# A two-layer kernel whose mixture rounds, early maxima and last head's splits are placed anew

**Profile.** The page is one execution under the profiler, slowest core; times in us unless marked ns, Lnnn a source line. Parts: engine busy times, 40 slices in busy tenths (PEclk is TensorE's granted clock), DMA queues, the critical chain, the costliest instruction groups (busy, mean ns, idle before and its releaser), DMA issues. The chain is left out here.

```text
span 1098.5 us, 17194 instructions; the slowest of 8 cores (1091.2 to 1098.5 us)
## 1 busy us (share of the span) xinstructions
PE 954.8 (87%) x5806; PEld 415.5 (38%) x5806; DVE 803.0 (73%) x1389; ACT 681.6 (62%) x1170; POOL 562.0 (51%) x621
## 2 busy tenths in 40 slices
PE   5989899899899998999999999889967688888846
PEld 2434333333343333333333344343423245555522
DVE  4696678787878788888877555676357859888456
ACT  5856466666666666666666764455545268788923
POOL 4988433433533344334343464554634268787933
PEclk9999999999999999999999999999989779999967
DMA  8400100000000001000000000000000000000000
GB/s 237 131 1 1 30 1 1 9 21 1 1 21 10 1 1 30 1 1 1 1 1 1 1 1 1 1 1 1 1 1 1 0 1 2 1 1 1 2 0 10
DMA packets 20006, 14.57 MB, mean 13 GB/s; under 512 B 5040, under 2 KB 17232, under 8 KB 19920
## 3 DMA queue, kind: packets, MB, share of 16 engines
q1 hardware_dynamic: 19920, 13.48, 4.6%
HBM read 10.06 MB, written 0.26 MB: 9 GB/s over the span
## 5 line engine op out<-in xcount | busy, mean ns | idle before, releaser
L745 POOL TENSOR_TENSOR HL<-H,HH 128x512 f16<-128x512 f32 x256 | 301.0, 1178 | 377.4 <-ACT HH L715 375.0
L1595 DVE TENSOR_REDUCE MX<-PS 128x2 f32<-128x1024 f32 x128 | 155.8, 1217 | 13.6 <-PE PS L1577 13.6
L715 ACT CAST HH<-H 128x512 f16<-128x512 f32 x256 | 156.7, 612 | 14.3 <-DVE H L811 14.1
L708 ACT ACTIVATE SG<-PS 128x512 f32<-128x512 f32 x150 | 89.5, 597 | 110.2 <-PE PS L354 109.6
L1588 ACT ACTIVATE P<-PS 128x1024 f32<-128x1024 f32 x128 | 131.2, 1025 | 40.5 <-PE PS L1571 39.6
L803 DVE SCALAR_TENSOR_TENSOR SG<-SG,PS 128x512 f32<-128x512 f32 x150 | 102.8, 685 | 66.8 <-ACT SG L708 65.3
L1411 POOL TENSOR_TENSOR PL<-P,PH 128x512 f16<-128x512 f32 x112 | 133.5, 1217 | 35.0 <-ACT PH L1389 33.6
L811 DVE SCALAR_TENSOR_TENSOR H<-SG,PS 128x512 f32<-128x512 f32 x106 | 72.5, 684 | 94.1 <-PE PS L354 66.8
L705 ACT ACTIVATE SG<-PS 128x512 f32<-128x512 f32 x106 | 63.0, 594 | 79.6 <-PE PS L354 79.1
L815 DVE TENSOR_TENSOR H<-SG,PS 128x512 f32<-128x512 f32 x150 | 103.0, 687 | 5.2
L352 PE MATMUL PS<-XTH,WG 128*128 128x512 f16 x256 | 99.0, 387 | 8.3 <-issue 3.9
(11 more groups left out here) (255 smaller groups left out, 1872.8 us busy)
## 6 DMA issues: line engine op xcount, KB each, us to landing
WST<-in_L_ffn_Wg SPq DMA_DIRECT2D x8, 256.0 KB, 5.4
WST<-in_L_ffn_Wu SPq DMA_DIRECT2D x8, 256.0 KB, 5.6
WST<-in_L_ffn_Wd SPq DMA_DIRECT2D x8, 256.0 KB, 6.8
KR<-KQ SPq DMA_DIRECT2D x48, 32.0 KB, 1.9
QA<-KQ SPq DMA_DIRECT2D x48, 32.0 KB, 1.9
X<-in_L_attn_x SPq DMA_DIRECT2D x4, 256.0 KB, 7.5
RMD<-in_L_ffn_down_proj SPq DMA_DIRECT2D x1, 512.0 KB, 8.3
RWQ<-in_L_attn_Wq SPq DMA_DIRECT2D x1, 256.0 KB, 4.2
```

The lines of the kernel that those rows point to most:

```text
L708: nc.scalar.activation(SG[:, n % 2, :], PS[:, ffn_bank(n, 0), :], ACT.Tanh, scale=0.5)\
L715: nc.scalar.copy(HH[:, m % 4, :], H32[:, m % 4, :]).then_inc(s["hi"], 1)
L745: nc.gpsimd.tensor_tensor(HL[:, m % 4, :], H32[:, m % 4, :], HH[:, m % 4, :], ALU.subtract).then_inc(s["h"], 1)
L1595: nc.vector.reduce_max(MX0[:, u % 2, i, 2 * pair:2 * pair + 2], PS[:, M0_BANK:M0_BANK + 2, :], AX.X)\
```

**Starting point.**

| | before |
|---|---|
| median of 3 runs | 1101.35 us (1101.33 to 1112.54) |
| profiled execution: its own time, span of its slowest core | 1100.5 us, 1098.5 us |
| busy share TensorE, VectorE, ScalarE, GpSimd | 87%, 73%, 62%, 51% |
| granted clock by core | 0.960 to 0.970 |

**Task.**

```python
x = L0_attn_x                                   # (2, 2048, 128)
x = x + 0.5 * L0_ffn(layernorm(x))              # 8 experts of 128 -> 512 -> 128, all of them, summed
x = x + L0_attn(layernorm(x))                   # 16 heads of 8, keys of the same residue mod 4
x = x + 0.5 * L0_ffn(layernorm(x))
x = x + 0.5 * L1_ffn(x_normed)                  # "mixture": 16 experts of 64, top 2 of a router
x = x + L1_attn(layernorm(x))                   # 8 heads of 64, one key/value head, all 2048 keys
x = x + 0.5 * L1_ffn(x_normed)
# L1_ffn: logits = x @ router; w = softmax(top2); gate = min(gate, 7); up = clip(up, -7, 7)
#         out = sum_e w_e * (((up + 1) * gate * sigmoid(1.702 * gate)) @ down_e + b_e)
```

**Change tried.** The mixture's rounds of groups 0 to 2 (kind "moe", to round 34) are given one to a step, without a stop at round 20; rounds 21 to 42 are gone through once more for group 3 alone (kind "back"), behind the FFN. Heads 0 to 3 have their maxima of the first three key groups taken early: 27 in the steps that close the FFN, 6 in rounds 21 to 23, 15 in rounds 32 to 42. The spare banks that group 3's rounds alternated with are no longer used by them, since the maxima have two of the three. A transpose of a normed group waits for each tile, not for all four. In attention's last head VectorE makes both fp16 parts of every third step, where it was every eighth.

```diff
         def norm_transpose(pe, p, g, bank):
-            norm_xn_wait(pe, p, g)
...
             for i in range(TG):
+                pe.wait_ge(chain(p).sem["xn"], nf(p, g) * TG + i + 1)
                 last = nc.tensor.transpose(PS[:, bank, i * P:(i + 1) * P], chain(p).xn[:, i, :], ID32[:, :])
...
-        halves = [(r, half) for r in range(-3, NG * PAIRS + 12) for half in range(2)]
-        ROUTE_LAST = halves.index(((NG - 1) * PAIRS - 3, 0))
-        moe_at, done_halves = {}, 0
-        for n in range(MOE_N, 400):
-            if n <= NORM_N - 32:
-                upto = min(2 * (n + 1 - MOE_N), ROUTE_LAST - 16)
-            elif n <= NORM_N:
-                upto = min(2 * (n + 1 - MOE_N), ROUTE_LAST)
-            else:
-                upto = min(done_halves + 2 + 2 * (done_halves < ROUTE_LAST), len(halves))
-            if upto > done_halves:
-                moe_at[n], done_halves = halves[done_halves:upto], upto
-        MOE_ALONE = min(r for n in moe_at for r, half in moe_at[n] if n > FFN_N + CF["evac"] and half == 0)
+        MOE_ALONE = NG * PAIRS
+        order_at, n = {}, MOE_N
+        EARLY = 4
+        query_r = (3 * PAIRS + 3, 3 * PAIRS + 4, 3 * PAIRS + 5, 3 * PAIRS + 7)
+        early = list(range(EARLY * (NG - 1) * TG))
+        for r in range(-3, 3 * PAIRS + 11):
+            if r == 3 * PAIRS - 11:
+                n = max(n, (NG + 3) * FSTEPS + CF["lo"] + 1)
+            give(n, ("moe", r, 0), ("moe", r, 1))
+            if r in query_r:
+                give(n, ("query", query_r.index(r), 0))
+            n += 1
+        n = FFN_N + 1
+        while n <= FFN_N + CF["lo"]:
+            give(n, *[("max", p, 0) for p in early[:3]])
+            n, early = n + 1, early[3:]
+        for r in range(3 * PAIRS - 3, NG * PAIRS + 11):
+            give(n, ("back", r, 0), ("back", r, 1))
+            some = 2 if r < 3 * PAIRS else 1 if r >= NG * PAIRS else 0
+            if r > NG * PAIRS + 6:
+                some = 2 if r < NG * PAIRS + 10 else len(early)
+            give(n, *[("max", p, 0) for p in early[:some]])
+            n, early = n + 1, early[some:]
...
-        FIRST, SECOND = (0, NG), (NG, NG + 1)
+        MOE_SPAN = dict(moe=(0, NG - 1), back=(NG - 1, NG))
+        SECOND = (NG, NG + 1)
...
-        EARLY = 2
-        early_q = {(28 + u, 1): u for u in range(EARLY)}
-        early_count = {(35, 0): 2, (35, 1): 2, (36, 0): 2, (36, 1): 2, (38, 1): 4, (39, 1): 4, (40, 1): 3, (41, 1): 3,
-                       (42, 1): 2}
...
-        def on_act(st):
-            return st % 8 != 7
+        def on_act(step):
+            return step % 8 != 7 if step < (HEADS - 1) * USTEPS else step % 3 != 2
```

More of the change, by code:

```diff
@@ L316, in norm_apply @@
                                         m.rs[:, i:i + 1], ALU.subtract, ALU.mult).then_inc(m.sem["xn"], 1)
-        def norm_xn_wait(v, p, g):
-            v.wait_ge(chain(p).sem["xn"], (nf(p, g) + 1) * TG)
         def norm_transpose(pe, p, g, bank):
-            norm_xn_wait(pe, p, g)
             if nf(p, g):
@@ L508, in program, with give, work @@
         MOE_N = closing_at[NG - 1] + A0["lo"] + 1
-        NORM_N = FFN_N + CF["lo"]
-        halves = [(r, half) for r in range(-3, NG * PAIRS + 12) for half in range(2)]
-        ROUTE_LAST = halves.index(((NG - 1) * PAIRS - 3, 0))
-        moe_at, done_halves = {}, 0
-        for n in range(MOE_N, 400):
-            if n <= NORM_N - 32:
-                upto = min(2 * (n + 1 - MOE_N), ROUTE_LAST - 16)
-            elif n <= NORM_N:
-                upto = min(2 * (n + 1 - MOE_N), ROUTE_LAST)
-            else:
-                upto = min(done_halves + 2 + 2 * (done_halves < ROUTE_LAST), len(halves))
-            if upto > done_halves:
-                moe_at[n], done_halves = halves[done_halves:upto], upto
-        N_STEPS = max(moe_at) + 1
-        MOE_ALONE = min(r for n in moe_at for r, half in moe_at[n] if n > FFN_N + CF["evac"] and half == 0)
+        MOE_ALONE = NG * PAIRS
+        order_at, n = {}, MOE_N
+        def give(n, *items):
+            order_at.setdefault(n, []).extend(items)
+        EARLY = 4
[19 more added lines that the diff above has]
+            n, early = n + 1, early[some:]
+        N_STEPS = n
+        def work(n):
+            return order_at.get(n, ())
         def ffn_at(n):
@@ L663, in layer0_pe @@
                     att0_project_pe(pe, sa, PROJECT_N.index(n))
[L664 to L674, removed]
+                for kind, x, half in work(n):
+                    if kind == "max":
+                        maximum_pe(pe, att_s[1], *early_list[x])
+                    elif kind == "query":
+                        normed(pe, 4, 0)
+                        claim_c(pe, att_s[1]["qlo"], x + 1)
+                        query_pe(pe, att_s[1], x, C_BANK)
+                    else:
+                        if (kind, x, half) == ("moe", -3, 0):
+                            normed(pe, 2, NG - 1)
+                        moe_pe(pe, moe_s, x, half, MOE_SPAN[kind], kv_s)
         def layer0_act(a, s, sa):
@@ L730, in layer0_act @@
                     norm_scale(a, 2, g)
[L731 to L734, removed]
+                for kind, x, half in work(n):
+                    if kind == "query":
+                        query_act(a, att_s[1], x, C_BANK)
+                    elif kind != "max":
+                        moe_act(a, moe_s, x, half, MOE_SPAN[kind], kv_s)
         def layer0_pool(pool, s, sa):
@@ L767, in layer0_pool @@
                         expert_lo(pool, nc.gpsimd, e, a)
-                if n in moe_at:
-                    for r, half in moe_at[n]:
-                        moe_pool(pool, moe_s, r, half, FIRST)
+                for kind, x, half in work(n):
+                    if kind in MOE_SPAN:
+                        moe_pool(pool, moe_s, x, half, MOE_SPAN[kind])
                 if n == MOE_N + 2:
@@ L839, in layer0_dve @@
                     norm_stats(v, 2, g)
[L840 to L852, removed]
+                if n == MOE_N:
+                    normed(v, 2, NG - 1)
+                if n == MOE_N + 6:
+                    nc.vector.memset(KB[64:96, :], 0.0).then_inc(c["one"], 1)
+                if n == MOE_N + 10:
+                    v.wait_ge(c["one"], 3)
+                    nc.vector.memset(KB[64:65, :], MSC).then_inc(c["one"], 1)
+                for kind, x, half in work(n):
+                    if kind == "query":
+                        query_dve(v, att_s[1], x, C_BANK)
+                    elif kind == "max":
+                        maximum_dve(v, att_s[1], *early_list[x])
+                    else:
+                        moe_dve(v, moe_s, x, half, MOE_SPAN[kind], kv_s)
         HI_LAG = 4
@@ L1212, in query_at, with by_dve_of @@
             return uu + 2 if EARLY <= uu + 2 < HEADS else None
-        def on_act(st):
-            return st % 8 != 7
+        def on_act(step):
+            return step % 8 != 7 if step < (HEADS - 1) * USTEPS else step % 3 != 2
+        def by_dve_of(step):
+            return step + 1 - by_act_of(step)
         def by_act_of(step):
-            return 7 * (step // 8) + min(step % 8 + 1, 7)
+            return sum(on_act(t) for t in range(step + 1))
         def att1_ready(eng):
@@ L1246, in maximum_pe @@
             kc, i = divmod(pos, TG)
+            if t == 0:
+                pe.wait_ge(ffn_s["prod"], FFN_N)
             if pos == 0:
                 pe.wait_ge(s["qlo"], u + 1)
+            if i == 0:
+                pe.wait_ge(kv_s["free"], 2 * kc + 1)
             if t >= 2:
@@ L1260, in maximum_dve @@
                 .then_inc(s["mx"], 1)
[L1262 to L1284, removed]
         def att1_pe(pe, s):
@@ L1314, in att1_pe @@
                     if n >= 2:
-                        if on_act((n - 2) % USTEPS):
+                        if on_act(n - 2):
                             pe.wait_ge(s["pha"], by_act_of(n - 2))
@@ L1326, in att1_pe @@
                     step = n - AVLAG
-                    if on_act(vst):
+                    if on_act(step):
                         pe.wait_ge(s["plp"], by_act_of(step))
                     else:
-                        pe.wait_ge(s["plv"], step // 8 + 1)
+                        pe.wait_ge(s["plv"], by_dve_of(step))
                     if vst == 0 and vu:
@@ L1378, in att1_act @@
                     if n >= 4:
-                        if on_act((n - 4) % USTEPS):
+                        if on_act(n - 4):
                             a.wait_ge(s["plp"], by_act_of(n - 4))
                         else:
-                            a.wait_ge(s["plv"], (n - 4) // 8 + 1)
+                            a.wait_ge(s["plv"], by_dve_of(n - 4))
                     nc.scalar.activation(P32[:, st % 4, :], PS[:, S_BANK + st % 2, :], ACT.Exp,
                                          scale=SCALE1).then_inc(s["p32"], 1)
-                    if on_act(st):
+                    if on_act(n):
                         if n >= RP:
@@ L1424, in att1_dve @@
```

(6 more changed lines are left out.)

**Predicted.** The prediction took TensorE to bound the end of the layer-0 FFN, with nothing full behind it. Its terms, 14 + 8 - 19 - 2 - 5 - 2 = -6 us, gave 1095 us, range 1082 to 1107.

**After the run.** New time over old: 1.006, so slower.

The changed kernel takes 1109.3 us (median of 20 runs, lowest 1107.0), the kernel before 1101.2 us (20 runs). The ratio is 1.006, 95% interval 1.004 to 1.0081: slower, by about 7 us. The ratios here compare undisturbed runs; a program on 8 cores also has executions in which some cores get a lower clock and which take 1% longer or more. The profiled execution took 1107.0 us, its slowest core 1105.2 us (1098.5 before).

A forecast was written before the change was run, and what follows sets the result against it.

The forecast's parts named there:

- The moved rounds cost +14 us under the FFN: Last 14 FFN steps: about 60 wide matmuls at 0.20 us each and small ones, charged in full on TensorE, +14 us.
- full, therefore charged by its matmuls: End of the layer-0 FFN: TensorE has no idle time, so moved work is charged 0.20 us per wide matmul.
- 27 maxima make the closing 8 us longer: FFN's closing, 10 us before: 27 maxima at 0.68 us of VectorE fill it with 18.4 us, +8 us.
- -19 us behind the norm: Closed FFN to attention's first scores: 57 us for 76 with group 3 alone in the back rounds, -19 us.
- The fear that the back rounds would keep their 3.2 us: Behind the FFN: routing latency and half clock keep 3.2 us a round, saving only about 4 us of the 19.
- that rival's 1110 us: Back rounds staying at 3.2 us each would end slower, near 1110 us; no chance of its own given.
- Transposes that start with their first tile, -2 us: Transposes of a normed group start with their first tile, saving 2 us.
- 24 steps without a maximum, -5 us: Attention: 24 steps lose their maximum, saving 0.2 to 0.26 us each, -5 us.
- Last head in thirds, -2 us: Attention's last head: second exponentials on ScalarE fall from 7/8 to 2/3 of steps, 16 x 0.21 x 0.65 us, -2 us.

**Why the prediction was wrong.**

I forecast 1095 us (1082 to 1107) from six terms that came to -6 us; the kernel took 1109.3, 1.006 times before. The forecast had the direction wrong.

The main cause of the loss is the place of the early maxima. 33 `reduce_max` of 0.68 us on VectorE stand between the FFN's last product and the first mixture round of the last key group (group 3), where every engine waits for one norm and one routing. The stretch from that product to the norm's end is called the closing below. Against the same kernel with the maxima where they had been, they, the two added query projections that they need and the spare banks given up for them made the closing 8.3 us longer, the stretch behind it, up to attention's first scores, 3 to 6 and the FFN's last steps 3.1, and gave attention back 5 us. With the 33 cut to 16 scores each, everything else in place, the closing fell by 5.7 us and the stretch behind it by 4.7, and the profiled execution took 1096.7 us where the changed kernel took 1107.0. By the runs as wholes the ratio to before came to 1.0013 (0.9996 to 1.003) from 1.006; on the cores with a mean clock of 0.95 or more the median span came to 1093.5 us from 1103.8, with 1095.7 before. The rest of the change, the rounds' new place, was even: alone, it made the last 13 FFN steps 22.7 us longer and the stretch behind about 22 shorter.

Step by step:

- **"The moved rounds cost +14 us under the FFN": the step that failed.** They cost 25.7 us over 13 FFN steps in the change (25.3 to 51.0), 22.6 without the two added queries; counted from the last step at which both kernels stood at the same round, 24.5 (67.9 to 92.4). Of the 14.5 us between the forecast's -6 and the +8.5 that the stretches add up to, 10.5 lie in this term. The count was short: 67 matmuls of 512 columns with the keys' and queries' projections, not 60, with small ones 17 us at 0.2155 us for one. And the steps were not full once the rounds were in them: TensorE idled 6.3 of 51.0 us, where it had not idled at all before. These waits were for parts of the moved work on VectorE, a query's (`Q`) and the mixture's (`GB`, `UC`):

```profile
PE PS L324 <- DVE Q L1255: 3.1, 1, 3.1
PE PS L1052 <- DVE GB L1150: 1.9, 2, 1.1
PE PS L349 <- DVE UC L1141: 1.3, 3, 0.9
```

  With one matmul for three in the moved work these steps lost 3.7 us, not the 9 or so that were taken out. So "full, therefore charged by its matmuls" was the wrong measure: an in-order train that takes in dependent work pays for its waits too. The Trainium skill says of the engines ("PSUM — Partial Sum Buffer", "Engine vs sequencer instructions"): the queues of ScalarE, VectorE and GpSimd are strictly first in, first out, and matmuls start and complete in program order. The trace agrees: the wait of 3.1 us is that of the transposes of a normed group. Their own input was complete after the first half of it (808.7 us); for the last 1.5 us, to 810.2, they stood behind a query's cast and low part, with which they share nothing but the bank.

- **"27 maxima make the closing 8 us longer": right in size.** 13.7 to 21.7 us. (It was not empty of matmuls before, as I had read: TensorE was busy 3.0 of the 9.9 us from 797.4 to 807.4, mostly transposes.) I had put this term in the sum and not asked what it was paid for: with attention's 5 us the early maxima already stood at a loss of 3, and the nine about the routing and the two added queries were put at nothing. What was put at nothing cost 4.2 us between the norm's end and group 3's first pair (by the cut to 16 scores) and 3.1 in the FFN's last steps. The Trainium skill ("VectorE: DVE Perf Modes", "The perf-mode tier table") gives `tensor_reduce` only the basic rate, whatever its operand; no run here compares rates, but the trace's 685 ns for 512 fp32 scores from PSUM and 172 for 16 show a time that grows with the length over a fixed part.

- **"-19 us behind the norm": right in size** (76.6 to 57.1, -19.5), but it hid two things: the moved rounds alone give about -22, and nine more maxima about the routing take back 3 to 6 (10.0 us from the norm's end to VectorE's first instruction of group 3's first pair of experts, 3.2 without them). The fear that the back rounds would keep their 3.2 us did not come true: from that instruction to the one of the eighth pair went 15.1 us, 2.2 a round, where before it was 21.4. Why they ran closer together was not tested. The time ended at that rival's 1110 us for another reason.

- **"Transposes that start with their first tile, -2 us": too large by what can be read.** That edit was not run alone, but two kernels differ up to attention by it only: the one with the rounds moved and nothing else, and the one with all of the change but the early maxima (its thirds come in the last head). With the tile-wise wait the closing is 0.6 to 0.7 us shorter on every core. The stretch behind is the same (53.2 and 53.3 us) on cores that were granted 0.76 in both, and from 0.6 longer to 2.3 us shorter on the others, which were granted 0.72 to 0.87; whether that clock is the edit's doing is open.

- **"24 steps without a maximum, -5 us": right.** Heads 0 to 2 lost 5.1 us.

- **"Last head in thirds, -2 us": wrong.** First to last exponential took 15.1 us before and 15.7 after, and with eighths put back the kernel took the same 1109.3. I had priced ScalarE by the 0.65 us of one exponential; back to back it starts one each 0.48 us (before, 1029.9 to 1033.7 us), 0.9 us a step where a step took 1.0, so ScalarE was not the bound, and VectorE's subtraction became a new wait, 1.7 us for ScalarE and 1.2 for TensorE's weight loads.

Summed as measured: +24.5 +8.0 -19.5 -4.5 = +8.5 us from FFN step 234 to the end; the two traced cores stood 1.7 us apart, the changed kernel ahead, at that step, which leaves 6.8, and their spans differ by 6.7. That lead of 1.7 is within what cores of one kernel differ by (721.6 to 725.9 us at that step before) and is no effect of the change.

**What to carry to other kernels.**

Idle time of one engine on a latency chain is no free room for another's work: an engine that is idle there is often the next link, and instructions put ahead of that link delay what stands behind it, while the place they were taken from returns only what they bound there. Here 33 maxima whose busy time was cut from 21.2 to 5.4 us gave 10.4 us back, 0.3 for each, and attention had gained 0.2 us for each of its 24 steps without one. Price work moved into a full in-order train by its matmuls and by the waits that it brings along, and count it from the code's loops, projections too. Where a trade is even by its large terms, as here 22.7 against 22, the outcome is decided by the small part that rides on it, so forecast each part's own balance, not the sum.

**What the runs showed of the hardware.**

With 66 of 153 matmuls taken out of a stretch in which TensorE waits for other engines, its granted clock there fell from a mean of 0.74 to 0.76, by core, to 0.56 to 0.62, and the stretch became 3.8 us shorter. Conversely the stretch with VectorE's maxima cut short was granted 0.84 to 0.86, with the same 153 matmuls in 52.4 us and not 57.1. The same program is granted different clocks on different cores there: with before's maxima put back, 0.87 and 51.0 us on two cores, 0.72 and 53.9 us on another. ScalarE's records of 128x512 exponentials last 0.59 to 0.70 us, but back to back one starts each 0.48 us. A `reduce_max` of 16 columns still took 0.17 us, a quarter of one of 512.
